# Order of the five mixes, slots between a projection and VectorE, and where y is normalised, in an audio tower kernel

## What was changed

The slots of the mixes are set anew: w's mix comes first, then v, k, r, g; td moves from slot 20 to 17, ww from 23 to 20, the second tanh product (m4) from 13 to 18. One semaphore per mix (xf_added) replaces two counters. VectorE takes r three slots after its projection (was one), ruk and out two after (was one). For the first group the xn additions of the mixes w, v and k are on VectorE instead of GpSimd. The places are worked out in slots 19 to 26 of walk 0 instead of 12 to 14, and a memset of o_rows goes from VectorE to GpSimd. y's first half is normalised, scaled and gated in slots 2, 3 and 5 of the next walk (was 30, 0 and 3), for the last group on VectorE. The third expert goes from slot 19 to 28 of walk 3, the fourth from 4 to 5 of walk 4; ScalarE's table loads move to fit.

```diff
--- before.py
+++ after.py
@@ -75,20 +75,22 @@
 AHEAD_SLOT = {"tok0": 0, "tok1": 1, "mean": 4, "var": 7}
 AHEAD_STEP = {"gate": 3, "cent": 5, "xn": 9, "sx": 10, "xxx": 11}
 DIFF_STEP = 26
-FRONT_SLOT = {"m": 12, "m4": 13, "td": 20, "ww0": 23, "ww1": 23, "v0": 18, "v1": 19, "k0": 21, "k1": 22, "r0": 24, "r1": 25,
-              **{f"delta{f}{c}": (17, 16, 15, 20, 23)[f] for f in range(NMIX) for c in range(NC)}}
-ADD_TURN = {2: 1, 1: 2, 3: 3, 4: 4}
-MIX_PART = {2: 0, 1: 1, 0: 2, 3: 0, 4: 1}
-MIX_AFTER = {3: "v1", 4: "k1"}
+FRONT_SLOT = {"m": 12, "m4": 18, "td": 17, "ww0": 20, "ww1": 20, "v0": 18, "v1": 19, "k0": 21, "k1": 22, "r0": 24, "r1": 25,
+              **{f"delta{f}{c}": (14, 16, 15, 19, 23)[f] for f in range(NMIX) for c in range(NC)}}
+RK_LAG, NOW_LAG, OUT_ADD_LAG = 3, 2, 2
+PLACES_STEP = {"place": 19, "turn": 24, "take": 26}
+MIX_PART = {0: 0, 2: 1, 1: 2, 3: 0, 4: 1}
+MIX_AFTER = {3: "td", 4: "v1"}
 LOAD_STEP = 10
 GATE_SLOT = {"g0": 1, "g1": 2}
 RUK_SLOT = {"ruk0": 3, "ruk1": 8}
-TABLE_SLOTS = {**{(n, u): name for n in range(NG) for u, name in ((7, "exp"), (12, "tanh"), (22, "exp"), (31, "tanh"))},
-               (NG - 1, 4): "gelu", (NG - 1, 8): "exp", (NG - 1, 12): "gelu", (NG - 1, 28): "gelu",
-               (NG, 4): "gelu", (NG, 9): "exp", (NG, 11): "gelu", (NG, 27): "exp", (NG, 29): "gelu", (NG + 1, 8): "exp"}
+TABLE_SLOTS = {**{(n, u): name for n in range(NG) for u, name in ((7, "exp"), (12, "tanh"), (20, "exp"), (31, "tanh"))},
+               (NG - 1, 4): "gelu", (NG - 1, 8): "exp", (NG - 1, 12): "gelu", (NG - 1, 29): "gelu", (NG - 1, 31): "gelu",
+               (NG, 4): "gelu", (NG, 9): "exp", (NG, 11): "gelu", (NG, 28): "exp", (NG, 29): "gelu", (NG + 1, 8): "exp"}
 SCAN_SLOT = {"var0": 27}
 TAIL_SLOT = {"var1": 9, "out0": 18, "out1": 20}
 TAKE_0, TAKE_1 = 23, 7
+NORM_STEP, AFFINE_STEP, GATE_STEP = (2, 12), (3, 13), (5, 15)
 YLAG = 5
 FRONT_BANKS, TAIL_BANKS = 4, 1
 
@@ -98,7 +100,7 @@
 NORM_SLOT = {"mean": 22, "var": 25, "turn0": 28, "turn1": 29, "turn2": 30}
 
 
-EXPERT_AT = [(n * UNITS + u) for n, u in ((NG - 1, 4), (NG - 1, 13), (NG - 1, 19), (NG, 4), (NG, 11), (NG, 16), (NG, 21), (NG, 26))]
+EXPERT_AT = [(n * UNITS + u) for n, u in ((NG - 1, 4), (NG - 1, 13), (NG - 1, 28), (NG, 5), (NG, 11), (NG, 16), (NG, 21), (NG, 26))]
 PICK_LAG, GATHER_LAG, HALF_LAG, OUT_LAG = -4, -2, 2, 4
 LISTS_SLOT, SPREAD_SLOT = (3, 6, 8, 10, 13, 15, 18, 20), 0
 LOAD_AT = {(1, 3): 0, (1, 13): 1, (1, 23): 2, (3, 1): 3}
@@ -317,8 +319,7 @@
         xn_ready = sem("xn_ready")
         sx_ready = sem("sx_ready")
         xxx_ready = sem("xxx_ready")
-        xf_ready = sem("xf_ready")
-        xw_ready = sem("xw_ready")
+        xf_added = [sem(f"xf_added{f}") for f in range(NMIX)]
         decay_ready = sem("decay_ready")
         r_copied = sem("r_copied")
         vrep_loaded = [sem(f"vrep_loaded{n}") for n in range(VREP_RING)]
@@ -430,6 +431,35 @@
 
             engine.tensor_tensor(diff[:, :, 0:cols(g)], x_in[:, 0:NC, 0:cols(g)], x_in[:, NC:2 * NC, 0:cols(g)],
                                  ALU.subtract).then_inc(diff_ready, 1)
+
+        def add_xn(engine, f, g):
+
+            for c in range(NC):
+                was_read(engine, f"delta{f}{c}", g)
+                last = engine.tensor_tensor(by_seq(x_f(f)[:, c, 0:cols(g)]), by_seq(x_f(f)[:, c, 0:cols(g)]),
+                                            xn[:, c, 0:SIZES[g], 1:T + 1], ALU.add)
+            last.then_inc(xf_added[f], 1)
+
+        def normalise(engine, c, g):
+
+            wait(engine, yrstd_ready, g * NC + c + 1)
+            engine.tensor_tensor(y[:, c, 0:cols(g)], y[:, c, 0:cols(g)], y_sq[:, c, 0:cols(g)],
+                                 ALU.mult).then_inc(yn_ready, 1)
+
+        def apply_gate(engine, c, g):
+
+            wait(engine, affine_ready, g * NC + c + 1)
+            was_read(engine, f"g{c}", g)
+            engine.tensor_tensor(y[:, c, 0:cols(g)], y[:, c, 0:cols(g)],
+                                 gate[:, g % 2, c, 0:cols(g)], ALU.mult).then_inc(z_ready, 1)
+
+        def finish_y(engine, u, g):
+
+            for c in range(NC):
+                if u == NORM_STEP[c]:
+                    normalise(engine, c, g)
+                if u == GATE_STEP[c]:
+                    apply_gate(engine, c, g)
 
         def make_sx(engine, g):
 
@@ -634,14 +664,14 @@
                     was_read(pe, "m" if f < NMIX - 1 else "m4", g)
                     single(use, g, tm_w2[:, f, out], m_a if f < NMIX - 1 else m_b)
                 elif use == "td":
-                    wait(pe, xw_ready, g + 1)
+                    wait(pe, xf_added[0], g + 1)
                     dense(use, g, lambda i: td_w1[:, i, :], lambda i: x_f(0)[:, i, :])
                 elif use in ("ww0", "ww1"):
                     was_read(pe, "td", g)
                     single(use, g, td_w2[:, out], td_h)
                 else:
                     f, weight = {"k": (1, w_k), "v": (2, w_v), "r": (3, w_r), "g": (4, w_g)}[use[0]]
-                    wait(pe, xf_ready, g * (NMIX - 1) + ADD_TURN[f])
+                    wait(pe, xf_added[f], g + 1)
                     if g == 0:
                         pe.wait_ge(big_ready, 16 * 4)
                         if use[0] == "v":
@@ -680,7 +710,7 @@
             def slot(n, u, ahead, front, scan, tail):
                 if n == 0 and u == AHEAD_SLOT["var"] + 1:
                     choose_rows()
-                if n == 0 and u == FRONT_SLOT["m4"] + 1:
+                if n == 0 and u == PLACES_STEP["turn"]:
                     turn_places()
                 b, off = divmod(u - YLAG, BATCH)
                 if off == BATCH - 1:
@@ -753,7 +783,6 @@
 
                 dve.wait_ge(counted, 1)
                 count = y_ps[0:E, 0:MT]
-                nc.vector.memset(o_rows[P - QUAD:, :, :], 0.0).then_inc(outputs_padded, 1)
                 nc.vector.memset(ones8, 1.0).then_inc(count_step, 1)
                 nc.vector.tensor_tensor(scale8[:], count, own_w, ALU.mult).then_inc(count_step, 1)
                 nc.vector.tensor_scalar(present, count, 1.0, None, ALU.min).then_inc(count_step, 1)
@@ -839,8 +868,7 @@
                     compare_lists(EARLY, E)
                 if n == 0 and u == FRONT_SLOT["m"]:
                     set_up()
-                    place_rows()
-                if n == 0 and u == FRONT_SLOT["m4"] + 1:
+                if n == 0 and u == PLACES_STEP["take"]:
                     take_places()
                 if n == NORM_WALK and u == NORM_SLOT["mean"] + 1:
                     filled(dve, "mean", MOE)
@@ -867,7 +895,7 @@
                         multiply((u + PAIR) % UNITS, scan + (u + PAIR) // UNITS)
                 if scan is not None:
                     for c in range(NC):
-                        if u == RUK_SLOT[f"ruk{c}"] + 1:
+                        if u == RUK_SLOT[f"ruk{c}"] + NOW_LAG:
                             use = f"ruk{c}"
                             filled(dve, use, scan)
                             was_read(dve, f"v{c}", scan)
@@ -881,9 +909,11 @@
                     g = tail
                     if u == TAKE_1:
                         take_y(1, g)
+                    if tail == NG - 1:
+                        finish_y(nc.vector, u, tail)
                     for c in range(NC):
                         use = f"out{c}"
-                        if u == TAIL_SLOT[use] + 1:
+                        if u == TAIL_SLOT[use] + OUT_ADD_LAG:
                             filled(dve, use, g)
                             wait(dve, res_ready, g + 1)
                             first = moe_cols(g)
@@ -910,8 +940,12 @@
                                 nc.vector.scalar_tensor_tensor(x_f(f)[:, c, 0:cols(g)], bank_of(use, g)[:, 0:cols(g)],
                                                                maa, sx[:, c, 0:cols(g)], ALU.add, ALU.mult) \
                                     .then_inc(read_sem(use, g), 1)
+                            if g == 0 and f < 3:
+                                add_xn(nc.vector, f, g)
+                    if g == 0 and u == PLACES_STEP["place"]:
+                        place_rows()
                     for c in range(NC):
-                        if u == FRONT_SLOT[f"r{c}"] + 1:
+                        if u == FRONT_SLOT[f"r{c}"] + RK_LAG:
                             use = f"r{c}"
 
                             wait(dve, r_copied, g * NC + c + 1)
@@ -937,7 +971,8 @@
                             .then_inc(read_sem("mean", g), 1)
                     if u == AHEAD_STEP["xn"]:
                         wait(dve, rstd_ready, g + 1)
-                        wait(dve, xf_ready, g * (NMIX - 1))
+                        for f in range(NMIX):
+                            wait(dve, xf_added[f], g)
                         for c in range(NC):
                             last = nc.vector.tensor_tensor(xn[:, c, 0:SIZES[g], 1:T + 1], by_seq(cent[:, c, 0:cols(g)]),
                                                            by_seq(rstd[:, 0:cols(g)]), ALU.mult)
@@ -978,6 +1013,9 @@
```

(38 more changed lines are left out.)

## The program it belongs to

```python
xxx = x + sx * time_maa_x                       # sx: the token before, minus x
m = jnp.tanh(xxx @ tm_w1).reshape(Bb, Tt, 5, A)
delta = jnp.einsum('btfa,fac->btfc', m, tm_w2)
mix = time_maa_wkvrg[None, None] + delta
xw, xk, xv, xr, xg = [x + sx * mix[:, :, i] for i in range(5)]
r = xr @ Wr; k = xk @ Wk; v = xv @ Wv; g = silu(xg @ Wg)
w = exp(-exp(time_decay + tanh(xw @ td_w1) @ td_w2))
def step(state, rkvw):
    a = k_t[..., :, None] * v_t[..., None, :]
    y = einsum('bhk,bhkv->bhv', r_t, state + u[None, :, :, None] * a)
    return w_t[..., :, None] * state + a, y
yn = (y - mu) * rsqrt(var + EPS) * ln_w + ln_b
return yn.reshape(Bb, Tt, Cc) * g @ Wo
```

## The kernel as it stood

| | before |
|---|---|
| median of 3 runs | 440.63 us (438.77 to 441.57) |
| profiled execution, time | 440.16 us |
| profiled execution, span of the slowest core | 438.3 us (all cores: 422.6 to 438.3) |
| TensorE matmul busy | 340.9 us (78%) |
| VectorE busy | 330.4 us (75%) |
| GpSimd busy | 234.8 us (54%) |
| ScalarE busy | 149.2 us (34%) |
| mean granted TensorE clock of that core | 0.866 |

### Its profile

The page is one execution under the profiler, slowest core; times in us unless marked ns, Lnnn a source line. Parts: engine busy times, 40 slices in busy tenths (PEclk is TensorE's granted clock), DMA queues, the critical chain, the costliest instruction groups (busy, mean ns, idle before and its releaser), DMA issues. The chain is left out here.

```text
span 438.3 us, 4289 instructions; the slowest of 8 cores (422.6 to 438.3 us)
## 1 busy us (share of the span) xinstructions
PE 340.9 (78%) x1222; PEld 167.2 (38%) x1222; DVE 330.4 (75%) x383; ACT 149.2 (34%) x252; POOL 234.8 (54%) x207
## 2 busy tenths in 40 slices
PE   0675999763999786499888695999958389977892
PEld 0232444210333222134333262565514247756460
DVE  2849413999996999998779989854749968786922
ACT  1142035241215333321355284314276035223730
POOL 1000434555698885779577647771827748534620
PEclk9969688866788787769998899999998889998999
DMA  7503052669757453663334657748475589998002
GB/s 171 159 0 94 2 139 50 155 175 215 203 130 177 122 143 93 142 179 108 107 84 113 182 138 207 176 90 243 140 197 147 188 145 243 274 255 289 7 0 80
DMA packets 32843, 63.12 MB, mean 144 GB/s; under 512 B 4144, under 2 KB 27696, under 8 KB 32816
## 3 DMA queue, kind: packets, MB, share of 16 engines
q1 hardware_dynamic: 21568, 35.46, 30.7%
q10 hardware_dynamic: 11248, 27.34, 24.6%
HBM read 58.67 MB, written 4.12 MB: 143 GB/s over the span
## 5 line engine op out<-in xcount | busy, mean ns | idle before, releaser
L994 POOL TENSOR_TENSOR rs<-r_s,state 128x500 f32<-128x500 f32 x128 | 156.5, 1234 | 83.8 <-DVE state L820 76.5
L820 DVE TENSOR_TENSOR_SCAN state<-w_ps,kv 128x500 f32<-128x500 f32 x120 | 140.1, 1183 | 0.0
L1037 POOL TENSOR_TENSOR mixed<-mixed,xn 128x500 f32<-128x500 f32 x40 | 45.4, 1158 | 82.6 <-DVE mixed L910 82.6
L805 DVE TENSOR_TENSOR kv<-vrep,k_ps 128x1000 f32<-128x1000 f32 x64 | 74.9, 1170 | 11.9 <-DMA vrep<-v_rows 5.5
L672 PE MATMUL y_ps<-rs,value_sum 128*32 128x500 f32 x256 | 38.3, 674 | 17.1 <-DVE y L830 9.0
L505 PE MATMUL front<-m_buf,tm_w 128*128 128x500 f32 x80 | 44.0, 692 | 0.0
L497 PE MATMUL front<-ahead_buf,mean_w 128*128 128x500 f32 x32 | 24.7, 916 | 22.7 <-DVE ahead_buf L931 12.7
L910 DVE SCALAR_TENSOR_TENSOR mixed<-front,params,sx 128x500 f32<-128x500 f32 x40 | 28.2, 731 | 17.5 <-PE front L505 17.4
L571 PE MATMUL front<-x_got,weights 128*128 128x104 f32 x256 | 32.6, 284 | 7.0 <-DMA weights<-in_W 5.3
L571 PEld LDWEIGHTS front<-x_got,weights 128*128 128x128 f32 x256 | 31.3, 199 | 15.4 <-issue 9.5
L497 PE MATMUL front<-ahead_buf,tm_w 128*128 128x500 f32 x32 | 21.7, 845 | 17.4 <-DVE ahead_buf L954 16.0
(11 more groups left out here) (126 smaller groups left out, 460.2 us busy)
## 6 DMA issues: line engine op xcount, KB each, us to landing
vrep<-v_rows SPq DMA_DIRECT2D x128, 250.0 KB, 4.1
weights<-in_W ACTq DMA_DIRECT2D x32, 512.0 KB, 9.4
ahead_buf<-in_x ACTq DMA_DIRECT2D x3, 1000.0 KB, 8.8
v_rows<-v_f ACTq DMA_DIRECT2D x8, 250.0 KB, 4.5
ahead_buf<-lists ACTq DMA_DIRECT2D x6, 298.0 KB, 9.6
out<-h_res ACTq DMA_DIRECT2D x3, 500.0 KB, 4.9
ahead_buf<-in_x SPq DMA_DIRECT2D x1, 1000.0 KB, 9.5
xn<-lists ACTq DMA_DIRECT2D x1, 298.0 KB, 19.3
```

The lines of the kernel that those rows point to most:

```text
L805: nc.vector.tensor_tensor(kv[:, count // PAIR % KV_RING, :, 0:cols(g)], vrep[:, at:at + PAIR, 0:cols(g)], keys, ALU.mult).then_inc(kv_read ...
L820: nc.vector.tensor_tensor_scan(state[:, u % RING, 1:cols(g) + 1], w, kv[:, (g * UNITS + u) // PAIR % KV_RING, u % PAIR, 0:cols(g)], 0.0, A ...
L994: nc.gpsimd.tensor_tensor(rs[:, (g * UNITS + u) % RS_RING, 0:cols(g)], r, state[:, u % RING, 0:cols(g)], ALU.mult) \
L1037: last = nc.gpsimd.tensor_tensor(by_seq(x_f(f)[:, c, 0:cols(g)]), by_seq(x_f(f)[:, c, 0:cols(g)]), xn[:, c, 0:SIZES[g], 1:T + 1], ALU.add)
```

## Forecast, written ahead of the run

The prediction took VectorE's program order as the bound, with VectorE standing still for projections that in-order TensorE had not reached. It summed 440.6 - 5.9 - 14 = 420.7 us, predicting 421 us with a range of 411 to 433.

## On the chip

The kernel now needs 6.2% less time.

| | before | after |
|---|---|---|
| median time, 10 runs each | 441.58 us (438.77 to 442.95) | 413.51 us (410.3 to 415.8 in nine, 439.4 in one) |
| ratio after to before, 95% interval | | 0.938 (0.934 to 0.943) |
| profiled execution, time and span of the slowest core | 440.16, 438.3 us | 413.14, 411.2 us |
| TensorE, VectorE, GpSimd, ScalarE busy | 340.9, 330.4, 234.8, 149.2 us | 323.2, 329.2, 224.2, 142.1 us |
| granted TensorE clock of that core | 0.866 | 0.903 |

The account below looks back on a forecast made before the run.

Parts of the forecast that it names:

- One to three slots of lag should hide these: Steady part: asking later should hide 39 us of VectorE's waits for the output projection, r and ruk, partly returning as another wait.
- the expert's move named only as a possible cost: Fourth scan: the third expert's later slot can cost something, as its weights' successors load beside the spread v rows; no size.
- The size of 14 us: Steady part: a little over a third of the 39 us of VectorE's waits counted as gained, 14 us.
- The term of 5.9 us: Before the first scan: with the places worked out later, the mixes' products start about 5.9 us sooner, all counted as gained.
- The additions of the first group on VectorE: Before the first scan: three additions of xn run on VectorE, taken as idle there, so they reduce the 5.9 us by nothing.
- The end: Last walk: GpSimd's 4.11 us wait for y's variance goes, but spreads precede the new normalising, so the output projection gains 0 us.

## Looking back

### Why the prediction was right in its range and wrong in what carried it

The forecast was 421 us in a range of 411 to 433, the measured time 413.5 against 441.6 before. It was made of 5.9 us before the first scan, 14 us from lags (VectorE asks for a projection some slots later) that hide its waits, and 0 at the end.

**Main cause, as shown.** Three parts of the change carry it: the third expert's products moved on TensorE from before those of r to behind them, the lags of two or three slots on VectorE, and the places of the tokens in the experts' lists worked out later. With these three alone in the kernel before, the median core at the higher clock (a mean of 0.88 or more) took 407.9 us, against 425.7 before and 406.3 with everything. The largest single piece is the third walk of scans, from 98.7 to 83.8 us as the median of the cores: the experts' slots alone bring it to 87.7, the lags alone to 94.6, both with the places to 84.3. How the 17.8 us of the three together divide between them these medians do not tell: the single gains add up to 13.1 us over cores at 0.88 or more and to 27.0 over those at 0.90 or more.

**The failed step: "One to three slots of lag should hide these", with the expert's move named only as a possible cost.** The lags alone took 4.1 us from that third walk and 5 us from the time. VectorE's wait for r in its second half only fell from 8.0 to 6.1 us, and waits of 5.7 us for the mixes stood beside it (1.2 before), since TensorE itself came to r late: it had 50.4 us of work in a stretch in which VectorE had 36.6, and 5.7 us of it, an expert's products, stood among those of k and ahead of r's. What was missing is a look at what TensorE does in that stretch, and in which order. Moving the expert alone took 11.0 us from the walk. It did not take experts' work out of the stretch: 81 of their products take 13.5 us in it before and 85 take 13.3 with the move, only that the third expert's stand behind r. From k's first product to r's last TensorE then took 13.6 us instead of 18.6, and VectorE's wait for r was 1.0 us. With lags, experts' slots and places together TensorE was busy 43.17 of 43.20 us there.

**The size of 14 us** for the walks with scans came out by luck of composition: the medians of walks 1 to 4 fell from 326.1 to 311.9 us, 14.2, but as -18.9 in walks 1 to 3 and +4.7 in walk 4, where the prediction had foreseen that the later expert can cost. With the experts' slots alone walks 4 and 5 grew by 8.3 us. The cause is argued only: with everything changed TensorE waited there 8.9 us for expert weights and VectorE 9.0 us for spread v rows, against 5.3 and 5.5 before; with the experts' slots alone it was 8.4 and 4.5 (the slowest core of each).

**The term of 5.9 us** was right in mechanism and too small. With the places moved alone, the time from the tanh of the first mix factors to the first scan fell from 33.1 to 26.7 us on the cores with the higher clock: 5.0 us of it is TensorE's idle time, and 1.3 is its clock, which had fallen behind the hole. On core 0 before, TensorE was busy 0.44 us from 36.0 to 41.0 us; from 38.2 to 45.0 it was granted 0.50 (the level of 1.2 GHz), and 1.00 (2.4 GHz) again from there to the first scan. The Trainium skill, page "TensorE: Matmul & The Clock Gate", section "Part 1: The HAM clock gate (the "warmup" mystery)", describes a clock that falls after idle time; the trace agrees with it here. The slowest core before took 38.35 us over the stretch at 0.77, and with everything changed all eight cores took 27.37 at 1.00. Not all of these 11 us are the change's: behind the hole that core was granted 0.81, and with the places alone four cores still had 0.82 to 0.83 with no hole and took 31.1 to 31.2 us.

**The additions of the first group on VectorE** were taken as free, and that was right as far as the runs show, though no run changed them alone: the stretch before the first scan took 26.7 us with them on GpSimd and 26.4 with them on VectorE, both with the places moved and the old order of the mixes. Two additions take 1.26 us on VectorE and 2.27 us on GpSimd. The Trainium skill, page "Trainium Architecture — The Big Picture", section "The five engines, in one table", calls GpSimd twice as slow as VectorE at streaming elementwise work; the trace has 1.8 times.

**The end** was forecast at 0, and walk 5 went from 28.8 to 30.0 us. GpSimd's wait for y's variance before its last products went, as said, and the eight spreads (the scattering of the experts' rows) stand before the new normalising. With y's normalising alone put back in the changed kernel the last walk took 30.0 us as well, and a wait of 7.05 us returned without a later end.

**The 28 us against the 20 that the terms give:** the sum of the walks' medians fell by 20.3 us, close to the 20 us forecast. The other 7.8 us go with the slowest core, and in part with its clock: in the profile of before it was one of two that were granted 0.81 from 40 to 200 us, and took 8.0 us more than the median core in walks 0 and 1; no core was granted 0.81 in the profile of after. That the measured time lies so far below the forecast is thus in part luck with the clock, as far as is known. In a second set of executions, where the changed kernel's slowest cores had 0.83 to 0.85, the gain was 20.3 us (446.1 to 425.7), ratio 0.954 (0.930 to 0.978). Whether the change itself makes such a spell of 0.81 rarer was not tried and stays open: all eight cores of the changed kernel had one in the profile of the second set.

**The order of the mixes** took part in no term. With the old order in the changed kernel the time was 427.1 us beside 425.7, which the intervals (a few per cent wide) do not tell apart, and the stretch before the first scan was 0.9 us shorter.

### What to carry to other kernels

Before an in-order engine's wait is hidden by asking later, read the awaited engine's own queue in that very stretch: how full it is (50.4 us of work against 36.6 here), and what stands ahead of the awaited result. Where work that nobody waits for stands ahead of it, put that work behind it; here this gave 11.0 us in the walk at an unchanged amount of experts' work, where asking later alone gave 4.1. Look too at where the moved work lands: with the expert's move alone the two later walks grew by 8.3 us, and only 3.8 us were left in the time (439.5 to 435.7). A hole on TensorE can cost more than its length when its clock falls behind it: here 5.0 us of idle time cost 6.4 us. Once a stretch is TensorE's alone, its length goes with the granted clock, so compare such kernels on cores of the same clock, and see whether the result depends on where the bound is drawn.

### What the runs showed of the hardware that was not expected

- The granted clock of TensorE can stay below full speed in a core that is never idle: with the places moved alone, core 0 had 0.81 from 42.0 to 67.7 us with TensorE busy 25.70 of 25.70 us, while core 2 of the same execution had 1.00 in the like stretch. Eight products of v or k took 4.28 us there, and 3.5 to 3.6 on core 2. Cores 1 and 2 of that execution, on one die, from 45 to 60 us:

```profile
45.00:60.00 15.00, 15.00 (x30) 6.46 (x29) 7.49 (x13) 4.17 (x6) 6.60 (x6) 0.81 0.48 138
```

```profile
45.00:60.00 15.00, 14.99 (x39) 6.34 (x38) 5.96 (x16) 7.51 (x13) 7.92 (x6) 1.00 0.48 125
```

- This 0.81 comes in spells, and two neighbouring cores share one. In all nine profiles a pair of cores (0 and 1, 2 and 3, and so on) has no such spell or one, of 159 to 161 us, with falls to 0.50 inside it: 39 to 199 us on cores 0, 1, 4 and 5 with the places alone, 40 to 200 on cores 4 and 5 before, 143 to 304 on cores 0 to 3 and 224 to 385 on the others in the changed kernel's second profile. A mean clock of 0.84 to 0.87 is that of a core with a spell, one of 0.88 to 0.93 of a core without. What starts a spell stays open.
- The same 183 products of the second half of the third walk took 42.11 us of TensorE time at 1.00 and 49.46 at 0.85. Walk 3 took 83.8 us in the changed kernel without a spell of 0.81 there and 92.6 with one. Before the change its second half took 56 us on cores at 0.94 and 0.97 alike, with 5.6 us in which TensorE stood still on core 0; no profile of that kernel has a spell there, so that it depended less on the clock is likely but not shown.
